# A graph network's final pass sums scattered lanes on TensorE, and its node rows are stored once

## The edit

In the first node pass the two stores to `t_x1` are gone, with the table; the pass that read it gathers and loads the 130-element rows of `t_x1e`. In the final pass TensorE adds the three lanes in PSUM by products with the identity, ScalarE doubles into an SBUF buffer `tmp` of its own, VectorE adds that buffer to PSUM once, and the order and lags of the stages on VectorE and ScalarE are changed.

```diff
-        t_x1 = dram("t_x1", [NP, D])
...
                     act.dma_start(node_rows(t_x1e, k, EXT), by_nodes(res[:, slot, :, 0:EXT]))\
                        .then_inc(stored[slot].sem, 16)
-                    for u in range(2):
-                        act.dma_start(node_rows(t_x1, k)[:, u, :, :], res[:, slot, 2 * u:2 * u + 2, 0:D])\
-                           .then_inc(stored[slot].sem, 16)
...
-                written_out(lambda c: pool_gather(pool, c, t_x1, dpt_i, D, summed_in, per=2))
+                written_out(lambda c: pool_gather(pool, c, t_x1e, dpt_i, EXT, summed_in, per=2))
...
-                    sp.dma_start(own_rows[:, slot, :, :], packed_rows(t_x1, k)).then_inc(norms_in[slot].sem, 16)
+                    sp.dma_start(own_rows[:, slot, :, :], packed_rows(t_x1e, k)).then_inc(norms_in[slot].sem, 16)
...
                     if not early_chunk(k, RING):
-                        sp.wait_ge(added.sem, added.at(LANES * (k - RING + 1)))
+                        sp.wait_ge(lanes_summed.sem, lanes_summed.at(k - RING + 1))
...
+            @block.tensor
+            def _(pe):
+                def sum_lanes(c):
+                    k = c.k
+                    pe.wait_ge(rows_in[c.lap].sem, rows_in[c.lap].at(16 * LANES * c.turn + 16 * LANES))
+                    if not early_chunk(k, RING):
+                        pe.wait_ge(levelled.sem, levelled.at(k - RING + 1))
+                    hold(pe, "pe")
+                    for l in range(LANES):
+                        mm = pe.matmul(ps[c.lap][:], ident[:], both[:, c.lap, l, :], start=l == 0, stop=l == LANES - 1)
+                    mm.then_inc(lanes_summed.sem, 1)
+                paced(pe, sum_lanes)
...
                 def add(c):
-                    k = c.k
-                    dve.wait_ge(rows_in[c.lap].sem, rows_in[c.lap].at(16 * LANES * c.turn + 16 * LANES))
+                    k, slot = c.k, c.slot
+                    dve.wait_ge(lanes_summed.sem, lanes_summed.at(k + 1))
                     dve.wait_ge(doubled.sem, doubled.at(k + 1))
                     hold(dve, "dve")
-                    for l in range(LANES):
-                        if l:
-                            dve.wait_ge(added.sem, added.at(LANES * k + l))
-                            hold(dve, "dve")
-                        dve.tensor_tensor(ps[c.lap][:], ps[c.lap][:], both[:, c.lap, l, :], ALU.add).then_inc(added.sem, 1)
-                    dve.wait_ge(added.sem, added.at(LANES * k + LANES))
+                    dve.tensor_tensor(ps[c.lap][:], ps[c.lap][:], tmp[:, slot, :], ALU.add).then_inc(added.sem, 1)
+                    dve.wait_ge(added.sem, added.at(k + 1))
...
-                piped(dve, (stats, 0), (scales_out, 3), (add, 2), (scales, 0))
+                piped(dve, (add, 2), (scales, 1), (scales_out, 3), (stats, 0))
...
                 def double(c):
-                    k = c.k
+                    k, slot = c.k, c.slot
                     act.wait_ge(shifted.sem, shifted.at(k + 1))
-                    if not early_chunk(k, RING):
-                        act.wait_ge(levelled.sem, levelled.at(k - RING + 1))
+                    if not early_chunk(k):
+                        act.wait_ge(added.sem, added.at(k - 1))
                     hold(act, "act")
                     for t in range(TPC):
-                        op = act.activation(ps[c.lap][:, t * P:(t + 1) * P], gat[:, c.lap, t, 0:D], ACT.Identity,
+                        op = act.activation(tmp[:, slot, t * P:(t + 1) * P], gat[:, c.lap, t, 0:D], ACT.Identity,
...
-                piped(act, (root, 0), (root_out, 3), (double, 1), (normalise, 3))
+                piped(act, (root_out, 2), (double, 1), (normalise, 3), (root, 0))
```

More of the change, by code:

```diff
@@ L324, in build @@
         lanes = [signal(f"lane{i}") for i in range(LANES)]
+        lanes_summed = signal("lanes_summed")
         sort_load, sort_key, sort_got, sort_put, sort_tile, sort_step, sort_run, sort_sum, sort_move = (
@@ L1082, in normalise @@
                     if not early_chunk(k):
-                        act.wait_ge(stored[slot].sem, stored[slot].at(48 * n))
+                        act.wait_ge(stored[slot].sem, stored[slot].at(16 * n))
                     hold(act, "act")
@@ L1094, in normalise @@
                        .then_inc(stored[slot].sem, 16)
-                    for u in range(2):
-                        act.dma_start(node_rows(t_x1, k)[:, u, :, :], res[:, slot, 2 * u:2 * u + 2, 0:D])\
-                           .then_inc(stored[slot].sem, 16)
                 skewed(act, root, normalise)
                 for s in range(2):
-                    act.wait_ge(stored[s].sem, stored[s].at(24 * C))
+                    act.wait_ge(stored[s].sem, stored[s].at(8 * C))
         gathered()
@@ L1103, in build @@
         chunkwise(x_b, x_e, repeats, per=4)
-        chunkwise(*ld, *keys_in, per=8)
-        chunkwise(*stored, per=24)
+        chunkwise(*ld, *keys_in, *stored, per=8)
         def gcn_pass(l):
@@ L1416, in build @@
         sums = lrg[:, 4096:8192].rearrange("p (s j v) -> p s j v", s=RING, j=2)
-        own_rows = lrg[:, 8192:8192 + 2 * TPC * D].rearrange("p (s t d) -> p s t d", s=2, t=TPC)
+        own_rows = lrg[:, 8192:8192 + 2 * TPC * EXT].rearrange("p (s t d) -> p s t d", s=2, t=TPC)
         stat = lrg[:, 9232:9232 + 96 * RING].rearrange("p (s v) -> p s v", s=RING)
```

## The program it belongs to

```python
x = _layernorm(x + L0(x, src, dst, edge_weight))        # pool, segment max
x = _layernorm(x + L1(x, src, dst))                     # four GCN layers, max over layers, linear
x = _layernorm(x + L2(x, edge_attr_3, edge_weight, src, dst))
# L3: msgs = nodes[ends] * filt;  nodes.at[starts].add(msgs)
x = _layernorm(x + L3(x, edge_attr_64, edge_index))     # so x is added twice, beside the scattered messages
```

## Baseline

| what | before |
|---|---|
| median of 3 runs | 6478.27 us (6473.31 to 6479.79) |
| the profiled execution | 6480.68 us, span 6479.1 us |
| busy VectorE (DVE) | 4866.7 us, 75% |
| busy TensorE (PE) | 4299.1 us, 66% |
| busy GpSimd (POOL) | 4019.9 us, 62% |
| busy ScalarE (ACT) | 3131.8 us, 48% |
| gathers of the first node pass | 680.9 to 1255.9 us |
| gathers of the pass that reads `t_x1` | 3578.9 to 4241.9 us |
| gathers of the final pass | 5754.4 to 6443.0 us |

### Its profile

The page is one execution under the profiler, slowest core; times in us unless marked ns, Lnnn a source line. Parts: engine busy times, 40 slices in busy tenths (PEclk is TensorE's granted clock), DMA queues, the critical chain, the costliest instruction groups (busy, mean ns, idle before and its releaser), DMA issues. The chain is left out here.

```text
span 6479.1 us, 116332 instructions
## 1 busy us (share of the span) xinstructions
PE 4299.1 (66%) x18623; PEld 2880.1 (44%) x18623; DVE 4866.7 (75%) x13184; ACT 3131.8 (48%) x7268; POOL 4019.9 (62%) x3943
## 2 busy tenths in 40 slices
PE   1999100099989997887888788879998677710000
PEld 0777000056656665555555566645554455510000
DVE  3999655488867776887888888878887766647777
ACT  0444333333345554443444677742224888834444
POOL 1776666477766655775765555555553888875554
PEclk9999555555555555555555777789998978755555
DMA  4666799944457876776777889866665666656665
GB/s 128 176 176 173 197 223 203 189 99 102 102 149 195 196 195 165 197 198 162 198 195 185 278 303 303 304 200 197 196 196 139 125 119 120 119 117 180 182 181 160
DMA packets 1122431, 1169.20 MB, mean 180 GB/s; under 512 B 149233, under 2 KB 826965, under 8 KB 1121886
## 3 DMA queue, kind: packets, MB, share of 16 engines
q1 hardware_dynamic: 490756, 613.96, 31.9%
q0 software_dynamic: 169344, 257.55, 22.0%
q10 hardware_dynamic: 462208, 296.52, 14.8%
HBM read 764.54 MB, written 417.01 MB: 182 GB/s over the span
## 5 line engine op out<-in xcount | busy, mean ns | idle before, releaser
L354 POOL DMA_INDIRECT gat<-t_h,pos_i x1176 | 1129.3, 960 | 601.2 <-issue 305.7
L1201 PE MATMUL ps<-gcn_w,scn 128*128 128x128 f32 x3136 | 1186.6, 481 | 116.4 <-DVE scn L1331 106.3
L1201 PEld LDWEIGHTS ps<-gcn_w,scn 128*128 128x128 f32 x3136 | 786.5, 307 | 342.0 <-issue 190.3
L1825 POOL DMA_INDIRECT t_acc<-dev,sidx x392 | 616.4, 1572 | 223.0 <-issue 95.9
L1269 ACT ACTIVATE res<-ps,ndst 128x128 f32<-128x128 f32 x1568 | 448.6, 370 | 510.6 <-PE ps L1203 510.4
L354 POOL DMA_INDIRECT gat<-t_x,dpt_i x392 | 370.1, 944 | 333.2 <-DVE lrg L1565 201.9
L354 POOL DMA_INDIRECT gat<-t_res,endp_i x392 | 369.8, 943 | 327.0 <-ACT ps L2135 227.3
L354 POOL DMA_INDIRECT gat<-t_res,pos_i x392 | 369.8, 943 | 295.1 <-PE ps L1663 168.9
L1331 DVE TENSOR_TENSOR_SCAN scn<-mask,scn,ps 128x512 f32<-128x512 f32 (+1 forms) x388 | 495.5, 1277 | 72.6 <-DVE ps L1327 69.9
L354 POOL DMA_INDIRECT gat<-t_agg,endp_i x392 | 379.8, 969 | 240.1 <-issue 109.4
L354 POOL DMA_INDIRECT gat<-t_x1e,src_i x392 | 401.1, 1023 | 150.6 <-issue 119.2
(11 more groups left out here) (283 smaller groups left out, 10836.3 us busy)
## 6 DMA issues: line engine op xcount, KB each, us to landing
t_h<-res ACTq DMA_DIRECT2D x392, 256.0 KB
lrg<-t_h SPq DMA_DIRECT2D x392, 256.0 KB
t_acc<-zer SPq DMA_DIRECT2D x294, 256.0 KB
brd<-r_ns SPq DMA_DIRECT2D x294, 256.0 KB
lrg<-t_acc SPq DMA_DIRECT2D x294, 256.0 KB
lrg<-e_src SPq DMA_DIRECT2D x196, 256.0 KB
t_res<-dev ACTq DMA_DIRECT2D x196, 256.0 KB
lrg<-t_res SPq DMA_DIRECT2D x196, 256.0 KB
```

The costliest lines, as they stand in the source:

```text
L354: pool.indirect_dma_start(gat[:, c.lap, t, 0:width], None, table, bass.IndirectOffsetOnAxis(ap=index[:, at:at + 1], axis=0))\
L1201: pe.matmul(ps[4 + slot][:, t * P:(t + 1) * P], scn[:, slot, t * P:(t + 1) * P], gcn_w[:, l, :], start=True, stop=False)
L1825: pool.indirect_dma_start(t_acc[lane], bass.IndirectOffsetOnAxis(ap=sidx[:, at:at + 1], axis=0), summed_rows[:, k % RING, t, :], None, com ...
```

## Expected

It took a ring of waits to bound the final pass, with no unit full, and transfers the first node pass. 6478 - 185 (final pass) - 65 (first node pass) + 10 (520-byte rows) = 6238 us, range 6190 to 6305.

## On the chip

The edit saved 4.1% of the run time.

The changed kernel took 6212.84 us (6208.88 to 6219.35) beside 6479.03 us for the kernel before: a ratio of 0.9587, with a 95% interval of 0.957 to 0.9605. The prediction of 6238 us lay 25 us above it.

What follows compares the result with a forecast made beforehand.

Steps and rivals of the forecast that it cites:

- two additions with their waits: Final pass: two of VectorE's three 699 ns additions per chunk go, about 0.85 us each with waits, 1.7 us a chunk.
- the order would cover a wait: Final pass: the new stage order lets each factor wait on VectorE be covered by an addition; no separate size given.
- VectorE's need in the forecast: Final pass: after the change VectorE would need about 4.7 us a chunk, less than GpSimd's 4.98.
- the new limit: Final pass: GpSimd, at 943 ns a gather plus 0.3 us of issue, needs 4.98 us a chunk and becomes the limit.
- 185 us: Final pass: gain from about 7.05 to about 5.15 us a chunk, 1.9 x 98 chunks.
- the forecast's 3.6 us a chunk: Final pass: TensorE's three 128x512 f32 products, about 1.2 us each at clock 0.50, run beside the path.
- one of five transfers: First node pass: one of about five 256 KB transfers per chunk goes, the one in 512-byte pieces.
- 65 us: First node pass: gain, as most of GpSimd's 87.2 us wait for VectorE goes; its floor is about 5 us a chunk.
- The 520-byte rows: Pass now reading 520-byte rows, with transfers at 0.90 and VectorE busy 573.38 of 640 us: 10 us added.
- The strongest way to slower: Final pass in lockstep, about 9 us a chunk: adds 190 us against 65 saved, about 6600 us; slower had chance 0.03.
- the ring of waits: Final pass before: ScalarE doubles into PSUM, VectorE passes over it three times, GpSimd waits 227.3 us; period about 7.05 us.

## Afterwards

### Why the prediction was right, and which terms were off

The cause of the gain is VectorE's step in the final pass. Before, that step with its three additions took 7.03 us a chunk, and GpSimd could not gather into a slot until ScalarE's doubling of the chunk four back, which waited for VectorE, had read it: GpSimd stood 227.3 us for that. With one addition left and the new order, GpSimd waits 4.0 us in all and gathers without a pause, 4.98 us a chunk. The whole pass went from 724.7 to 509.7 us, 215 of the 271 us between the two profiled executions (266 between the medians).

**The split and the order both count, and they overlap.** The forecast said that two additions with their waits were 1.7 us a chunk and that the order would cover a wait. With the split alone (TensorE sums the lanes, VectorE adds once), in the old order of the stages, the pass's gathers fell from 688.6 to 530.4 us (1.61 us a chunk); with the order alone, three additions kept, to 613.7 us (0.76 us a chunk); with both, to 488.3 us. So VectorE's need in the forecast, about 4.7 us a chunk, fits (7.03 - 1.61 - 0.76 is 4.66), and the new limit was named rightly: GpSimd's gathers.

**The final pass was sized 30 us too small.** The forecast set 5.15 us a chunk, 0.17 us above GpSimd's own 4.98, and said 185 us. The pass runs at 4.98, with the DMA share up from 0.61 to 0.84 and no price for it, which is 17 us; and the drain after the last gather, which the forecast left out, shrank from 36.1 to 21.4 us.

**TensorE lay beside the path, but the forecast's 3.6 us a chunk came out by luck.** It put each of the three products at 1.2 us, from 599 ns at full clock and a granted clock of 0.50. But 599 ns is the mean of one record, and in the trace a 128x512 f32 product is two: 588 records for the 294 products of this pass, 196 for the 98 of the opening pass. So a chunk's sum is six records. The first six of the pass, at a granted clock of 0.50, kept TensorE busy for 5.14 us before the seventh began; by that (an estimate) the sum would have been longer than GpSimd's 4.98 us a chunk, and the limit, had the clock stayed where the forecast left it. It did not stay: TensorE was idle in this pass before, at 0.50 throughout, and its own work brought the higher of the two levels (1.2 and 2.4 GHz) for most of the stretch, 0.85 in the mean. Two sums from the middle of the pass, the first at a granted clock of 1.00, the second at 0.63 in the mean:

```profile
5950.17 2.81 PE L2076 MATMUL ps<-lrg,ident 128*128 128x512 f32 x6 [0.47 <-ACT dev L2157]
5955.23 4.51 PE L2076 MATMUL ps<-lrg,ident 128*128 128x512 f32 x6 [2.25 <-ACT dev L2157]
```

Over the pass TensorE was busy 345.0 us for 582 records, 3.56 us a chunk: a price too low (at full clock the three products took 2.81 us, not 3 x 0.6) and a clock too low cancelled. The Trainium skill, "TensorE: Matmul & The Clock Gate", What's actually happening, gives 1.2 GHz for an idle array and 2.4 for a busy one, and the trace agrees, with 0.50 in the idle pass before and 1.00 in the first of these two sums.

**The first node pass: right in direction and near in size, but its limit was half understood.** The forecast called the transfers the limit at a share of 0.94, counted the removed stores as one of five transfers, and expected most of GpSimd's 87.2 us of waits to go, 65 us. The pass gave 52 us, with 40.6 us of the waits left; in two further profiles with one table stored 18.6 and 22.8 us were left, and the pass, up to the first gather of the next, was 62 and 60 us shorter than the 607.8 us before. The stores' traffic was a real cost: put back as writes that nothing waits for, it cost 41 us. But the share misled, for much of it was slow reads and not bytes, and 0.88 to 0.91 remained without the stores. All nodes without an incoming edge gather the same row of the table in this pass. With each of them gathering the row of its own number instead (a kernel that computes other sums for them), and both tables still stored, a gather's packet of about 2 KB fell from 254 to 133 ns, the transfers moved 252 GB/s in place of 219, and the gathers came from 575.0 to 504.0 us. Taking the stores away as well then brought only 2.5 us more: GpSimd gathered at its own pace in both kernels, with 6.1 and 3.7 us of waits for VectorE, and the stores' traffic fitted beside it. With the change alone, the packets stayed as slow as before or became slower, 253 to 284 ns in three profiles, so GpSimd's floor was not reached.

The Trainium skill, "Perfetto Trace Analysis", Identifying the Most-Contended Engine, says to judge DMA by the bandwidth used and not by occupancy, which 16 engines make misleading. This case bears it out: 0.94 stood for 215 GB/s in the first node pass, and 0.90 for 304 GB/s in the pass that reads the 520-byte rows. Applied to the rows of before, it would have asked what made those transfers slow.

**The 520-byte rows cost no time.** The forecast added 10 us for gathers and loads of 130 elements in place of 128. The gathers of that pass took 663.0 us before and 663.6 after, at a share of 0.90 and 0.92 and busy VectorE unchanged at 573 us. The gathers' packets did get longer, from 98 to 116 ns (11.4% of the engines' time before, 13.5% after), but GpSimd stood 202 us for VectorE in this pass either way, and that hid it.

**The strongest way to slower did not come.** It needed products, doubling, addition and statistics in lockstep, about 9 us a chunk, and the pass ran at 4.98; the lags kept them apart. While TensorE made the sum that starts at 5955.23 us, ScalarE doubled another chunk (5957.04) and VectorE made the addition of a third (5958.82).

**The misses partly offset each other.** The final pass gave 30 us more than forecast and the wider rows cost 9 us less; the first node pass gave 13 us less. Together that is about the 25 us by which the forecast lay too high.

What stays open: why many reads of one row are slow was not taken further. The first node pass of the changed kernel took 532.2 us of gathers in one profile and 517 to 518 us in two others with one table stored; its gather packets took 284 ns in the first and 253 and 259 ns in the others, and why they differ is not known. Of the final pass, TensorE's sum and ScalarE's buffer of its own were not measured apart.

### What to carry to other kernels

When no engine is full, follow what GpSimd or a loader waits for before it may reuse a buffer: the length of the step that frees it is the period, and work moved off that step pays nearly one for one (1.61 us of a forecast 1.7) until the next engine's own floor, which the rows give (here 4 x (944 + 300) ns). Before a mean of the trace is taken as the price of an instruction, count its records. A DMA share near 1 with low GB/s is a question and not an answer: divide each queue's time by its packets and compare with other passes, and look for indices that repeat, before a transfer is priced by its bytes.

### What the runs showed of the hardware that was not expected

- Gathers that often read one row take about twice as long a packet of 2 KB (238 to 284 ns in six profiles) as the same gathers with spread rows (133 ns with two tables stored, 120 with one). Where such reads are most frequent, in the second half of the stretch, a packet got longer, not shorter, when the other traffic went (290 to 311 ns with the stores, 338 to 367 without).
- A gather of 520-byte rows costs GpSimd what one of 512 bytes costs, 944 ns in the median of both, while its packets take 116 ns of the engines in place of 98.
- A 128x512 f32 product is two records of the trace: three products took 2.81 us at a granted clock of 1.00, and over 5.1 us at 0.50.
- In the final pass the transfers went from 182 to 262 GB/s at a share of 0.84 with next to no wait of GpSimd's left (4.0 us for the doubling): the 0.61 before was set by the ring of waits, not by the transfers.
